# Attention scores: three bf16 parts on 108 rows replaced by two fp32r parts on two row halves

**Profile.** One profiled execution on the slowest core, in us unless ns is written; L12 is line 12 of the kernel. 1 busy time (PEld: TensorE's weight loads), 2 busy tenths in 40 slices (PEclk: granted clock), 3 DMA queues, 4 the chain that ended last, 5 costly groups with the idle time before them and its releaser, 6 DMA issues.

```text
span 495.1 us, 10081 instructions
## 1 busy us (share of the span) xinstructions
PE 431.3 (87%) x3365; PEld 309.6 (63%) x3365; DVE 336.4 (68%) x645; ACT 257.7 (52%) x424; POOL 135.2 (27%) x163
## 2 busy tenths in 40 slices
PE   1886478999997997999987997999998999998996
PEld 0455113557686884566687884566687884566996
DVE  3896687776677887765777877755687878435531
ACT  1121013886653336786653355786553346877453
POOL 1455001331410333232310334132310334101142
PEclk9997656999999899999999999999998999998998
DMA  8975640101455003101554003102553003000000
GB/s 240 252 227 165 146 111 9 51 4 33 135 149 118 0 26 100 50 3 33 148 149 103 1 26 99 50 2 64 153 140 77 0 26 98 2 3 2 1 25 24
DMA packets 35903, 37.69 MB, mean 76 GB/s; under 512 B 4602, under 2 KB 34001, under 8 KB 35861
## 3 DMA queue, kind: packets, MB, share of 16 engines
q1 hardware_dynamic: 35861, 37.08, 27.8%
HBM read 27.37 MB, written 9.45 MB: 74 GB/s over the span
## 4 chain that ended last, share of the span: by engine, by line
PE 51%; DVE 22%; issue 12%; ACT 4%; DMA 4%; SPq 4%; POOL 2%; DVEq 1%; ACTq 0%; POOLq 0%
PE Cb L480 9%; PE A L434 8%; PE B L464 8%; PE B L684 7%; DVE mx L1005 5%; PE A L368 5%; PE Db L661 2%; PE Cb L661 2%; DVE mx L1012 2%; DVE st L913 1%; DMA Pr<-in_w_ada 1%; DVE oL L1129 1%; DMA KS<-qk_scratch 1%; SPq L282 1%; DVE B L1073 1%
## 5 line engine op out<-in xcount | busy, mean ns | idle before, releaser
L1005 DVE TENSOR_REDUCE mx<-A 128x1 f32<-128x512 f32 x208 | 134.4, 687 | 37.1 <-PE A L434 36.9
L795 ACT ACTIVATE Pr<-B 128x1024 f32<-128x1024 f32 x128 | 126.5, 1018 | 61.7 <-PE B L464 60.9
L434 PE MATMUL A<-KS,QS 108*128 108x512 bf16 x208 | 81.7, 397 | 21.1 <-DVE mx L1005 13.4
L464 PE MATMUL B<-QS,KS 111*128 111x256 bf16 x512 | 77.1, 277 | 1.1 <-DMA QS<-mr 0.6
L480 PE MATMUL Cb<-Pr,V 128*32 128x256 f32 x1024 | 68.5, 385 | 0.0
L464 PEld LDWEIGHTS B<-QS,KS 111*128 111x128 bf16 x512 | 47.0, 99 | 28.5 <-issue 10.4
L684 PE MATMUL B<-W2H,oH 128*128 128x288 f32 x144 | 55.9, 388 | 0.2 <-POOL oL L1314 0.2
L434 PEld LDWEIGHTS A<-KS,QS 108*128 108x128 bf16 x208 | 20.3, 98 | 46.3 <-DVE mx L1005 26.3
L880 ACT ACTIVATE FQ<-Cb,biasC 128x256 f32<-128x256 f32 x36 | 17.1, 475 | 55.3 <-PE Cb L669 55.3
L684 PE MATMUL B<-W2H,oL 128*128 128x288 f32 x144 | 43.1, 299 | 0.0
L1270 POOL TENSOR_TENSOR qk<-FQ,qk 126x512 bf16<-126x512 f32 (+1 forms) x20 | 25.9, 1294 | 63.0 <-DVE qk L998 63.0
(11 more groups left out here) (205 smaller groups left out, 896.4 us busy)
## 6 DMA issues: line engine op xcount, KB each, us to landing
QS<-qk_scratch SPq DMA_DIRECT2D x96, 72.0 KB
KS<-qk_scratch SPq DMA_DIRECT2D x96, 72.0 KB
qk_scratch<-qk SPq DMA_DIRECT2D x16, 378.0 KB
xs<-in_x SPq DMA_DIRECT2D x4, 576.0 KB, 3.8
x<-in_x SPq DMA_DIRECT2D x4, 576.0 KB, 4.4
out<-x SPq DMA_DIRECT2D x8, 288.0 KB, 2.2
QS<-mr SPq DMA_DIRECT2D x96, 2.0 KB
Pr<-in_w_ada SPq DMA_DIRECT2D x6, 216.0 KB, 5.5
```

The costliest lines, as they stand in the source:

```text
L434: pe.matmul((A[n % 2] if bank is None else bank)[:, :], QS[0:QROWS, h, qb * P:(qb + 1) * P], KS[0:QROWS, h, :], start=True, stop=True).the ...
L464: i = pe.matmul(BB[u % 2][:, j // 2, half_of(j % 2)], KS[0:MROW + 3, g * G + j, kb * P:(kb + 1) * P], QS[0:MROW + 3, g * G + j, half_of(p ...
L795: act.activation(Pr[:, u % 4, :, :], BB[u % 2][:, :, :], ACT.Exp, scale=SCALE).then_inc(ex, 1)
L1005: dve.tensor_reduce(mx[:, g % 2, column(n):column(n) + 1], (A[n % 2] if bank is None else bank)[:, :], AX, ALU.max, negate=True).then_inc( ...
```

**Old kernel.**

| | before |
|---|---|
| device time, median of 3 | 501.98 us (498.52 to 503.39) |
| profiled execution: time, span | 496.88 us, 495.1 us |
| PE (TensorE matmul) busy | 431.3 us, 87% |
| PEld (weight load, overlaps PE) busy | 309.6 us, 63% |
| DVE (VectorE) busy | 336.4 us, 68% |
| ACT (ScalarE) busy | 257.7 us, 52% |
| POOL (GpSimd) busy | 135.2 us, 27% |
| chain that ended last | PE 51%, DVE 22%, issue 12% |

**Task.**

```python
ada = silu(c) @ W_ada + b_ada
shift_msa, scale_msa, gate_msa, shift_mlp, scale_mlp, gate_mlp = split(ada, 6)
h = modulate(layernorm(x), shift_msa, scale_msa)
q, k, v = heads(h @ W_qkv + b_qkv)                    # 16 heads of 18
attn = softmax(einsum('blhd,bmhd->bhlm', q * 18**-0.5, k))
x = x + gate_msa * (einsum('bhlm,bmhd->blhd', attn, v) @ W_proj + b_proj)
h = modulate(layernorm(x), shift_mlp, scale_mlp)
return x + gate_mlp * (gelu(h @ W_fc1 + b_fc1) @ W_fc2 + b_fc2)
```

**Patch.** Queries and keys are split into two fp32r parts, and three products of parts (high-high, high-low, low-high) make 54 rows; two rows hold the parts of the maximum. Even heads lie on partitions 0 to 63 and odd heads on 64 to 127 of the stacks, each now [128, 8, 512] in 4 bytes. In `scores` the four matmuls of a quartet alternate between the halves, and the two halves write different PSUM banks. `row_max` uses one head's half at a time; its order alternates even and odd heads. VectorE's second operation and GpSimd's third part of the split go away; the negated maximum is split in two instead of three.

```diff
-QROWS = 6 * D
+NPART = 2
+TERMS = ((0, 0), (0, 1), (1, 0))
+QROWS = len(TERMS) * D
 MROW = QROWS
+HALF = 64
+NPAIR = H // 2
...
-        QS, KS = sb("QS", [P, H, L], bf16), sb("KS", [P, H, L], bf16)
+        QS, KS = sb("QS", [P, NPAIR, L], f32r), sb("KS", [P, NPAIR, L], f32r)
...
-        scr = nc.dram_tensor("qk_scratch", (3, 2 * H * D, L), bf16, kind="Internal").ap()
+        scr = nc.dram_tensor("qk_scratch", (NPART, 2 * H * D, L), f32, kind="Internal").ap()
...
+        def head_and_block(p, n):
+            return p % 2 * 2 * G + n // (2 * HT) * 2 + n % 2, p // 2 * HT + n // 2 % HT
+
+        def rows_of(h, n):
+            return slice(HALF * (h % 2), HALF * (h % 2) + n)
...
         def row_max(b, p, n, bank=None):
...
-            pe.matmul((A[n % 2] if bank is None else bank)[:, :], QS[0:QROWS, h, qb * P:(qb + 1) * P], KS[0:QROWS, h, :],
+            r = rows_of(h, QROWS)
+            pe.matmul((A[n % 2] if bank is None else bank)[:, :], QS[r, h // 2, qb * P:(qb + 1) * P], KS[r, h // 2, :],
                       start=True, stop=True).then_inc(p1, 1)
...
         def scores(b, p, u):
...
             for j in range(G):
-                i = pe.matmul(BB[u % 2][:, j // 2, half_of(j % 2)], KS[0:MROW + 3, g * G + j, kb * P:(kb + 1) * P],
-                              QS[0:MROW + 3, g * G + j, half_of(p // 2)], start=True, stop=True)
+                r, h = rows_of(j, MROW + NPART), 2 * g + j // 2
+                i = pe.matmul(BB[u % 2][:, j % 2, half_of(j // 2)], KS[r, h, kb * P:(kb + 1) * P],
+                              QS[r, h, half_of(p // 2)], start=True, stop=True)
...
         def second(b, i):
...
-            dve.scalar_tensor_tensor(out=FQ[0:n, i % 2, :], in0=qk_bank(b, i)[0:n, :], scalar=biasC[0:n, FM + m:FM + m + 1],
-                                     in1=qk3[0:n, k, 0, :], op0=ALU.add, op1=ALU.subtract).then_inc(qr, 1)
-            dve.wait_ge(qr, QKT * b + i + 1)
-            dve.tensor_copy(qk3[0:n, k, 1, :], FQ[0:n, i % 2, :]).then_inc(q2, 1)
+            dve.scalar_tensor_tensor(out=QK[k][0:n, 1, :], in0=qk_bank(b, i)[0:n, :], scalar=biasC[0:n, FM + m:FM + m + 1],
+                                     in1=QK[k][0:n, 0, :].bitcast(f32), op0=ALU.add, op1=ALU.subtract).then_inc(qr, 1)
...
-        def third(b, i):
-            gp, n, k = nc.gpsimd, qk_rows(ORDER[i]), i % QB
-            gp.wait_ge(q2, QKT * b + i + 1)
-            gp.tensor_tensor(qk3[0:n, k, 2, :], FQ[0:n, i % 2, :], qk3[0:n, k, 1, :], ALU.subtract).then_inc(q3, 1)
```

More of the change, by code:

```diff
@@ L43 @@
 PER = [len(range(i, QKT, QB)) for i in range(QB)]
-QROWS = 6 * D
+NPART = 2
+TERMS = ((0, 0), (0, 1), (1, 0))
+QROWS = len(TERMS) * D
 MROW = QROWS
+HALF = 64
+NPAIR = H // 2
+assert MROW + NPART <= HALF
 FM = FF // P
@@ L52 @@
 N1 = G * TT
+MROWS = 2 * (TT // 2) * NPART * 16
+STACK = 2 * len(TERMS) * 2 * 16
 def qk_rows(m):
@@ L78, in build @@
         WpH, WpL, WpR = sb("WpH", [P, KC, C], f32r), sb("WpL", [P, KC, C], f32r), sb("WpR", [P, C], f32r)
-        QS, KS = sb("QS", [P, H, L], bf16), sb("KS", [P, H, L], bf16)
+        qs_at = nc.sbuf_base
+        QS, KS = sb("QS", [P, NPAIR, L], f32r), sb("KS", [P, NPAIR, L], f32r)
         Pr = sb("Pr", [P, 4, 2, L], f32)
         V = sb("V", [P, TT, H, 32], f32)
-        qk3 = sb("qk3", [P, QB, 3, L], bf16)
+        qk2 = sb("qk2", [P, QB - 1, NPART, L], f32r)
         FT = sb("FT", [P, 3, L], f32)
+        fq_at = nc.sbuf_base
         FQ = sb("FQ", [P, 2, L], f32)
+        qkx = nc.alloc_sbuf_tensor_at("qkx", [P, NPART, L], f32r, offset=fq_at)
         rnd = sb("rnd", [P, L], f32r)
@@ L109, in build @@
         rec = sb("rec", [P, N1], f32)
-        mr = sb("mr", [16, 2, 3, P], bf16)
+        mr = sb("mr", [16, 2, NPART, P], f32r)
         mres = sb("mres", [16, P], f32)
-        QSF = QS[:, :, :].rearrange("p a b -> p (a b)").bitcast(f32)
-        KSF = KS[:, :, :].rearrange("p a b -> p (a b)").bitcast(f32)
+        QSF = nc.alloc_sbuf_tensor_at("QSF", [P, NPAIR * L], f32, offset=qs_at)
+        KSF = nc.alloc_sbuf_tensor_at("KSF", [P, NPAIR * L], f32, offset=qs_at + NPAIR * L * 4)
         cS = FT[0:B, 0, 0:C]
@@ L130, in build @@
         adaB = X1S[:, 3 * C:4 * C]
-        scr = nc.dram_tensor("qk_scratch", (3, 2 * H * D, L), bf16, kind="Internal").ap()
+        QK = [qk2[:, 0], qk2[:, 1], qkx]
+        scr = nc.dram_tensor("qk_scratch", (NPART, 2 * H * D, L), f32, kind="Internal").ap()
         gscr = nc.dram_tensor("gate_scratch", (B, 2, C), f32, kind="Internal").ap()
@@ L165, in build @@
         ln1s, ln1v, ln2s, ln2v, xn1, xn2 = (sem(n) for n in ("ln1s", "ln1v", "ln2s", "ln2v", "xn1", "xn2"))
-        h1h, h1r, h2h, h2r, qr, q2, vf, mxd, mread, mstep, om, onh, onl, oxr, pjt, pjx, gs, yt, yd, gsp = (sem(n) for n in (
-            "h1h", "h1r", "h2h", "h2r", "qr", "q2", "vf", "mxd", "mread", "mstep", "om", "onh", "onl", "oxr", "pjt", "pjx",
+        h1h, h1r, h2h, h2r, qr, vf, mxd, mread, mstep, om, onh, onl, oxr, pjt, pjx, gs, yt, yd, gsp = (sem(n) for n in (
+            "h1h", "h1r", "h2h", "h2r", "qr", "vf", "mxd", "mread", "mstep", "om", "onh", "onl", "oxr", "pjt", "pjx",
             "gs", "yt", "yd", "gsp"))
-        g_init, g_rs1, g_rs2, h1l, h2l, q3, g_gb, g_x1, g_x2, g_wp, g_w1, g_wq = (sem(n) for n in (
-            "g_init", "g_rs1", "g_rs2", "h1l", "h2l", "q3", "g_gb", "g_x1", "g_x2", "g_wp", "g_w1", "g_wq"))
+        g_init, g_rs1, g_rs2, h1l, h2l, g_gb, g_x1, g_x2, g_wp, g_w1, g_wq = (sem(n) for n in (
+            "g_init", "g_rs1", "g_rs2", "h1l", "h2l", "g_gb", "g_x1", "g_x2", "g_wp", "g_w1", "g_wq"))
         rinv, xnr, ln1a, ln2a = sem("rinv"), [sem("xnr1"), sem("xnr2")], sem("ln1a"), sem("ln2a")
@@ L210, in column @@
         def column(n):
-            return n % HT * 2 * G + n // HT
+            return n % 2 * 2 * G + n // 2 % HT * G + n // (2 * HT)
+        def head_and_block(p, n):
+            return p % 2 * 2 * G + n // (2 * HT) * 2 + n % 2, p // 2 * HT + n // 2 % HT
+        def rows_of(h, n):
+            return slice(HALF * (h % 2), HALF * (h % 2) + n)
         def tiles_of(q):
@@ L223, in mrow @@
         def mrow(sp, b, p):
-            sp.wait_ge(mstep, 3 * (NG * b + p + 1))
-            h0 = p % 2 * 2 * G
+            sp.wait_ge(mstep, NG * b + p + 1)
+            h0 = p % 2 * G
             for q in range(HT):
                 t0 = (p // 2 * HT + q) * P
-                for j in range(3):
-                    sp.dma_start(QS[MROW + j:MROW + j + 1, h0:h0 + 2 * G, t0:t0 + P],
-                                 mr[q * 2 * G:(q + 1) * 2 * G, p % 2, j, :]).then_inc(d_mrow[p % 2], 16)
+                for par in range(2):
+                    for j in range(NPART):
+                        r, n = HALF * par + MROW + j, par * 2 * G + q * G
+                        sp.dma_start(QS[r:r + 1, h0:h0 + G, t0:t0 + P].bitcast(f32),
+                                     mr[n:n + G, p % 2, j, :].bitcast(f32)).then_inc(d_mrow[p % 2], 16)
         def parts_out(sp, b, i):
             m = ORDER[i]
-            sp.wait_ge(q3, QKT * b + i + 1)
+            sp.wait_ge(qr, QKT * b + i + 1)
             r, n = m * SLOTS * D, qk_rows(m)
-            sp.dma_start(scr[:, r:r + n, :].rearrange("j r t -> r j t"), qk3[0:n, i % QB, :, :]).then_inc(d_scr[i % QB], 16)
+            sp.dma_start(scr[:, r:r + n, :].rearrange("j r t -> r j t"),
+                         QK[i % QB][0:n, :, :].bitcast(f32)).then_inc(d_scr[i % QB], 16)
         def tiles_there(sp, count, n):
@@ L258, in front @@
                 sp.wait_ge(v_w2, 4)
-                sp.wait_ge(d_one, 16)
+                sp.wait_ge(v_one, 1)
+                ones(sp)
             if read[0] is not None:
@@ L265, in front @@
             parts_out(sp, b, 4)
+            if first_batch(b):
+                sp.wait_ge(d_one, 16 * 2)
             tiles_there(sp, count, 4)
@@ L270, in front, with ones, part @@
                 stacks(sp, g, read[g])
+        def ones(sp):
+            for r in (MROW, HALF + MROW):
+                sp.dma_start(KS[r:r + NPART, :, :].rearrange("p h (a t) -> p (h a) t", t=P).bitcast(f32),
+                             mr[0:NPART, 0, 0, :].bitcast(f32).unsqueeze(1).to_broadcast([NPART, NPAIR * L // P, P])).then_inc(d_one, 16)
         def stacks(sp, g, read):
             q0, k0 = g * G * D, (H + g * G) * D
-            def part(j, r0):
-                return scr[j, r0:r0 + G * D, :].rearrange("(h r) t -> r h t", r=D)
-            hs = slice(g * G, (g + 1) * G)
+            def part(j, r0, par):
+                return scr[j, r0:r0 + G * D, :].rearrange("(h s r) t -> s r h t", s=2, r=D)[par]
+            hs = slice(2 * g, 2 * g + 2)
             if read is not None:
                 sp.wait_ge(p2, read)
-            for i, (j, k) in enumerate(((0, 0), (0, 1), (0, 2), (1, 0), (1, 1), (2, 0))):
-                sp.dma_start(QS[i * D:(i + 1) * D, hs, :], part(j, q0)).then_inc(d_stk[g], 16)
-                sp.dma_start(KS[i * D:(i + 1) * D, hs, :], part(k, k0)).then_inc(d_stk[g], 16)
```

(48 more changed lines are left out.)

**After the run.** Slower: a run takes 6.6% more time than it did.

The changed kernel takes 534.66 us (median; 527.31 to 537.81) against 501.51 us: 1.066 times as long, 95% interval 1.060 to 1.073.

What follows compares the result with a forecast made beforehand. The prediction took TensorE to bound the kernel, 431 of 495 us busy. Attention, splitting and MLP row maxima summed to 502 - 14 - 4 + 35 = 519 us, lowered to 517, range 494 to 538.

Steps and rivals of the forecast that it cites:

- This term: MLP stages: each 54-row maximum among full-height matmuls pays two shape switches, 0.35 us; 35 us over three batches.
- The steps ahead of the dense ones: MLP stage: thirteen sparser row maxima add some 2 us a batch, the rest being hidden.
- The rest of the stage: Dense MLP steps, paced by TensorE: each of nine grows by 1.0 us, 9.5 us a batch.
- an fp32r row maximum costs what a bf16 one does: Row maxima: streaming 512 columns costs as before, since fp32r matmuls of 256 columns already start 0.11 us apart.
- the attention term: Attention: score pairs side by side save 2.8 us a batch in passes 0 and 1, 0.7 in 2 and 3; 14 us.
- most of the saving in passes 2 and 3: Attention: projections and transposes between the scores eat most of the saving there, leaving 0.7 us a batch.
- the shorter splitting: Query and key splitting: fewer VectorE, GpSimd operations and scratch packets save perhaps 4 us, mainly in the prologue.
- pairs don't overlap and switches cost: Slow case: score pairs don't run side by side and shape switches cost; about 533 us.
- the other side: Faster case: 54-row maxima without an exposed switch, pairs overlapping fully; about 482 us; chance of faster 0.23.

**Why the prediction was wrong.**

It forecast the right side, 517 us; the measured 535 us lies twice as far from the kernel before, though inside the stated range of 494 to 538.

**The main cause of the measured slowdown is the change of array height around each row maximum of the MLP stage.** Row maxima of 54 rows stand singly among matmuls of 128 rows; the array enters and leaves the half-height shape for each. A dense MLP step, which holds three of them, went from 2.34 to 3.48 us, and three MLP stages together grew by 30.5 us. With these maxima alone put at 128 rows, of other data, the changed kernel took 500.07 us, 1.006 times the kernel before, instead of 1.066. The bf16 kernel with nothing but these maxima cut to 54 rows took 515.44 us, 1.037 times as long.

**This term was forecast well.** The prediction read 0.17 us per switch off the weight loads around 32-row matmuls in the prologue and put 0.35 us on each maximum. Measured: (3.48 - 2.34) / 3 = 0.38 us. It forecast 35 us and 30.5 came. The steps ahead of the dense ones, with one or two maxima each and put at 2 us a batch, gave 1.3, 2.1 and 0.8 us (in the second MLP stage 24.6 us instead of 22.5 up to the first dense step). The rest of the stage, put at 9.5 us a batch, gave 8.1 to 9.4: nine steps at 1.14 would be 10.3, but one of the nine had been 0.9 us longer before (3.24 us instead of 2.33), as TensorE waited for VectorE's maxima there, and it waits no longer.

**The assumption that an fp32r row maximum costs what a bf16 one does held at full height, not at half.** With fp32r maxima at 128 rows the dense step took 2.37 us. At half height it was 3.16 us in bf16 and 3.48 in fp32r, 0.11 us more for each maximum. The weight load lasts 186 ns instead of 98 ns; that it stands uncovered at a switch, and that the 0.11 us go there, is argued from these numbers, not shown.

**The step that failed is the attention term: -14 us forecast, +15.0 measured in the profiled execution.** One part of it was mis-sized, another left out.

- A quartet of score matmuls was to fall from 0.44 to 0.22 us by running its pairs side by side, and a pair of key blocks by 0.35 us. The overlap is real: with all four matmuls on one half a lone quartet took 0.67 us, in pairs 0.44. But at full height in bf16 it had taken 0.43, and the matmuls before it now keep it waiting 0.09 us longer. The half height has to be entered and left around such a quartet too; the prediction charged switches to the MLP maxima, and in attention allowed only that other matmuls eat most of the saving in passes 2 and 3. Where two quartets stand together the gain shows, 0.98 to 0.67 us, and a pair of key blocks in pass 1 took 2.22 us instead of 2.41. Gains and losses cancel: at full clock the passes took 11.9 and 16.4 us instead of 11.7 and 16.4.
- The clock was left out, and the stretches in which it was low hold all of the loss. In the first stretch of attention it went from 1.00 to 0.67 in the second batch, and the stretch from 16.5 to 20.8 us; over the four batches the first stretches lost 13.3 of the 15.0 us, and the other 1.7 us lie in one more stretch, at 0.87. The bf16 kernel with nothing but its score matmuls cut to 56 rows showed the same, 23.9 us at 0.71, and took 531.96 us, 1.063 times as long. So half-height score matmuls by themselves are enough to bring the clock down; what part of these stretches is clock and what part changes of shape is not separated. That the attention stages in other executions lose as much isn't known: in the changed kernel with the MLP maxima at full height the four stages took 53.5, 50.3, 50.3 and 45.2 us, at mean clocks of 0.84, 0.93, 0.93 and 0.85, against 50.0, 48.7, 48.7 and 41.0 us before, 10.9 us in all.

**The 4 us forecast for the shorter splitting came, but mostly at another place.** They were forecast mainly in the prologue; it was 1.3 us there and 3.4 us in the four stretches between attention and MLP. No run took the splitting by itself, so what exactly shortened those is not shown.

Forecast and measured, for the profiled executions: MLP +35 and +29.4 (the last stage included), attention -14 and +15.0, splitting -4 and -4.7.

The time forecast for "pairs don't overlap and switches cost", 533 us, matched the measured one for a wrong reason: the pairs do overlap. The 482 us named for the other side would be 484 by the prediction's own terms (502 - 14 - 4); nothing hangs on it.

**What to carry to other kernels.**

Before a matmul is packed into half of the array, count the places where its neighbours have another shape: here each lone row maximum cost 0.3 us in bf16 and 0.4 in fp32r, more than the 0.23 us that running in pairs saved a whole quartet. Packing paid where packed matmuls stood together (two quartets, 0.98 to 0.67 us), so one would regroup them first (not tried here), or leave single ones at full height (with other data in their place the kernel took 500.07 us instead of 534.66). And read the granted clock beside the busy time of each stretch, as a stage can lose by it what it gains in instructions.

**What was not expected of the hardware.**

The granted clock fell with half-height matmuls although TensorE was busy all the time. In the changed kernel with all scores put on one half, a stretch of 20.2 us was busy for 20.2 us at a clock of 0.53, close to the lower level of 1.2 GHz; 111-row scores at the same place in the kernel before, busy for 11.03 of 11.70 us, ran at 1.00, the level of 2.4 GHz. Both attention stages follow an idle time of TensorE at the loop's turn (1.82 us with all scores on one half, 2.69 us before), and the longer one stands where the clock stayed up, so this gap alone does not explain it. Half-height scores alone were enough (0.71 in the bf16 kernel with only these cut to 56 rows). What share the row maxima have stays open: with all row maxima of the loop at full height and only the score pairs at 56 rows, the first stretch still ran at 0.78 to 0.84 in three batches and at 1.00 in the fourth.
